# Sixteen value transfers, two x buffers, three moved operations, and the expert sum on VectorE

## The edit

The values are computed in plain token order, so the copy `xnT_v` goes, and 16 transfers of 64 KB, not 4 of 256 KB, put them in place. x has two buffers, each with its own semaphore, and the copy `x_keep` goes. Three operations move: SyncE's second `shift` ahead of the values and of x, ScalarE's second normalisation ahead of the first exponential of the next pair, TensorE's fourth expert ahead of the second row sums. VectorE multiplies and adds each expert into `acc` in one operation for each tile of 128 tokens, and GpSimd's `add_expert` goes.

```diff
 def load_x(p):
-    reuse(sp, xn_ready, p)
-    reuse(sp, x_kept, p)
-    sp.dma_start(xs[:, :, :], pair_of(x_pairs, p)).then_inc(x_loaded, 16)
+    reuse(sp, xn_ready, p - 1)
+    reuse(sp, x_added, p - 1)
+    sp.dma_start(xs[p % 2][:, :, :], pair_of(x_pairs, p)).then_inc(x_loaded[p % 2], 16)
...
 def values(p):
-    for i in (0, 2, 1, 3):
-        sp.dma_start(v_diag[p % 2][KB * i:KB * i + KB, :, :, :], v_tok[:, i, :, :]).then_inc(v_in, 16)
+    for q in range(P // KB):
+        for i in (0, 2, 1, 3):
+            sp.dma_start(v_diag[p % 2][KB * i:KB * i + KB, q, :, :], v_tok[KB * q:KB * q + KB, i, :, :]).then_inc(v_in, 16)
...
     # SyncE, step(p)
     front(p + 1)
+    shift(p, 1)
     values(p + 1)
     load_x(p + 2)
-    shift(p, 1)
     shift(p + 1, 0)
...
     # GpSimd: add_expert(p - 1, 0..5) leave step(p); residual reads xs[p % 2]
-    pool.tensor_tensor(acc[:, :, :], acc[:, :, :], y_w[:, e % 2, :, :], ALU.add).then_inc(combined, 1)
...
     # ScalarE, step(p): front_v and keep_x go
+    second_norm(p)
     exp(p + 1, 0)
-    second_norm(p)
     first_half(p)
...
     # VectorE, weigh(p, e)
-    reuse(dve, combined, E * p + e - 1)
-    nc.vector.tensor_tensor(y_w[:, e % 2, :, :], banks[e % len(banks)][:, :].rearrange("p (t c) -> p t c", t=TT),
-                            combine[:, :, e:e + 1].to_broadcast([P, TT, C]), ALU.mult).then_inc(weighted, 1)
+    if e:
+        dve.wait_ge(weighted, E * p + e)
+    else:
+        dve.wait_ge(base_ready, p + 1)
+    for t in range(TT):
+        last = nc.vector.scalar_tensor_tensor(acc[:, t, :], banks[e % len(banks)][:, t * C:t * C + C], combine[:, t, e:e + 1],
+                                              acc[:, t, :], ALU.mult, ALU.add)
+    last.then_inc(weighted, 1)
...
     # TensorE: front_v(p) reads xnT and no longer waits for xv_ready; step(p)
+    lower(f, 3)
     row_sums(p, 1)
-    lower(f, 3)
     max_rows(p + 1, 0)
     project(p)
```

More of the change, by code:

```diff
@@ L165, in layer_program @@
         bg_col = sb("bg_col", [8, 1])
-        xs = sb("xs", [P, TT, C])
-        x_keep = sb("x_keep", [P, TT, C])
+        xs = [sb(f"xs{n}", [P, TT, C]) for n in range(2)]
         x_res = sb("x_res", [P, TT, C])
@@ L177, in layer_program @@
         xnT = sb("xnT", [P, TOK])
-        xnT_v = sb("xnT_v", [P, TOK])
         q_parts = sb("q_parts", [P, 3, TOK], BF16)
@@ L220, in layer_program @@
         hidden = sb("hidden", [P, HIDS, TOK])
-        y_w = sb("y_w", [P, 2, TT, C])
         acc = sb("acc", [P, TT, C])
@@ L246, in layer_program @@
         w_split = sem("w_split")
-        x_loaded = sem("x_loaded")
-        x_kept = sem("x_kept")
+        x_loaded = [sem(f"x_loaded{n}") for n in range(2)]
         x_added = sem("x_added")
@@ L258, in layer_program @@
         xnT_ready = sem("xnT_ready")
-        xv_ready = sem("xv_ready")
         q_ps = sem("q_ps")
@@ L309, in layer_program @@
         weighted = sem("weighted")
-        combined = sem("combined")
         stored = sem("stored")
@@ L313, in layer_program @@
         NSP, NVP, NMP, NKP = 2 * NSU, 2 * NVU, 2 * NMAX, 2 * NKS
-        STACK_IN, SHIFT_IN = 16 * (2 * TERMS + 1), 16 * NR
+        STACK_IN, SHIFT_IN, V_IN = 16 * (2 * TERMS + 1), 16 * NR, 16 * G * (P // KB)
         NC_DMA, NWA_DMA, NW_DMA = 1, 2, 9
@@ L398, in store @@
             def store(p):
-                sp.wait_ge(combined, E * p + E)
+                sp.wait_ge(weighted, E * p + E)
                 sp.dma_start(pair_of(out_pairs, p), acc[:, :, :]).then_inc(stored, 16)
@@ L404, in step @@
                     front(p + 1)
+                shift(p, 1)
+                if p + 1 < PAIRS:
                     values(p + 1)
@@ L456, in residual @@
             def residual(p):
-                pool.wait_ge(x_kept, p + 1)
+                pool.wait_ge(x_loaded[p % 2], 16 * (p // 2 + 1))
                 reuse(pool, x2_ready, p)
[L460 to L468, removed]
-                pool.tensor_tensor(acc[:, :, :], acc[:, :, :], y_w[:, e % 2, :, :], ALU.add).then_inc(combined, 1)
+                pool.tensor_tensor(x_res[:, :, :], xs[p % 2][:, :, :], bp[:, None, :].to_broadcast([P, TT, C]), ALU.add).then_inc(x_added, 1)
             def add_keys(p, b, lo, hi):
@@ L491, in step @@
                 add_keys(p, 0, 4, NKS)
-                if prev:
-                    add_expert(p - 1, 0)
-                    add_expert(p - 1, 1)
                 if more:
                     add_keys(p, 1, 0, NKS)
-                if prev:
-                    add_expert(p - 1, 2)
                 if loads:
                     front_root(p + 2)
-                if prev:
-                    add_expert(p - 1, 3)
                 inverse_root(moments2, x2_moments, var_eps2[:, :], x2_var, rstd2[:, :], x2_rstd, center2[:, :], x2_center, p)
@@ L505, in step @@
                     residual(p + 1)
-                if prev:
-                    add_expert(p - 1, 4)
-                    add_expert(p - 1, 5)
             front_root(0)
@@ L521, in _ @@
                 step(p)
-            for e in range(E):
-                add_expert(PAIRS - 1, e)
         @block.scalar
@@ L534, in front_norm @@
             def front_norm(p):
-                act.wait_ge(x_loaded, 16 * p + 16)
+                act.wait_ge(x_loaded[p % 2], 16 * (p // 2 + 1))
                 reuse(act, xnT_ps, p)
-                normalise(xn, xs, rstd, center, x_center, p).then_inc(xn_ready, 1)
+                normalise(xn, xs[p % 2], rstd, center, x_center, p).then_inc(xn_ready, 1)
             def second_norm(p):
@@ L547, in front_x @@
                 nc.scalar.activation(xnT[:, :], up_ps[0][:, :], ACT.Copy).then_inc(xnT_ready, 1)
[L549 to L560, removed]
             def front_qk(p, n):
@@ L628, in step @@
                     front_qk(p + 1, 1)
-                    front_v(p + 1)
                 if prev:
                     weight_rows(f)
-                if more:
-                    keep_x(p + 1)
                 if prev:
@@ L666, in _ @@
             front_qk(0, 1)
-            front_v(0)
-            keep_x(0)
             act.wait_ge(bias_ps, 2)
@@ L706, in front_stats @@
             def front_stats(p):
-                dve.wait_ge(x_loaded, 16 * p + 16)
-                layernorm_stats(xs, stats, x_stats, moments, x_moments, p)
+                dve.wait_ge(x_loaded[p % 2], 16 * (p // 2 + 1))
+                layernorm_stats(xs[p % 2], stats, x_stats, moments, x_moments, p)
             def front_qk(p, n):
@@ L723, in front_v @@
                 dve.wait_ge(v_ps, p + 1)
-                reuse(dve, v_in, 16 * G * p)
+                reuse(dve, v_in, V_IN * p)
                 by_head = v_tok[:, :, :, :].rearrange("p n t c -> p (n t c)")
@@ L965, in front_v @@
                 pe.wait_ge(qk_rest, 2 * p + 1)
-                pe.wait_ge(xv_ready, p + 1)
                 for t in range(TT):
-                    last = mm(up_ps[1][:, t * C:t * C + C], xnT_v[:, t * P:t * P + P], wa[:, 2 * C:3 * C], start=True, stop=True)
+                    last = mm(up_ps[1][:, t * C:t * C + C], xnT[:, t * P:t * P + P], wa[:, 2 * C:3 * C], start=True, stop=True)
                 last.then_inc(v_ps, 1)
@@ L1039, in value @@
                 if u == 0:
-                    pe.wait_ge(v_in, 16 * G * (p + 1))
+                    pe.wait_ge(v_in, V_IN * (p + 1))
                     pe.wait_ge(y_ready, 2 * p + 1) if b else reuse(pe, xl_ready, p)
@@ L1206, in step @@
                     maxima(p + 1, 0, 5, NMAX)
-                row_sums(p, 1)
                 if prev:
                     lower(f, 3)
+                row_sums(p, 1)
                 if more:
```

## The computation

```python
x = x + attn(layernorm(x))            # q, k, v; rope by head index; causal softmax; W_proj
h = layernorm(x)
gate_logits = h @ Wg + bg
topk_w, topk_idx = top_k(gate_logits, 2); topk_w = softmax(topk_w)
combine = sum(one_hot(topk_idx, 6) * topk_w[..., None], axis=-2)
y = gelu(h @ W1[e] + b1[e]) @ W2[e] + b2[e]          # for each expert e
out = x + sum_e combine[:, e] * y[e]
```

## The kernel as it stood

| | |
|---|---|
| median of 3 runs | 548.11 us (548.05 to 551.67) |
| profiled execution | 544.45 us, span 542.6 us, mean granted TensorE clock 0.933 |
| busy | PE 75%, PEld 52%, DVE 55%, ACT 50%, POOL 49% |
| GpSimd adds weighted experts (L469) | 61.7 us in 48, mean 1285 ns |
| GpSimd sums over keys (L484) | 107.9 us in 120 and 31.4 us in 15 |
| VectorE weighs experts (L845) | 30.9 us in 45, mean 686 ns |
| ScalarE permutes xnT (L553), keeps x (L560) | 9.0 us and 4.9 us, 8 each |
| chain that ended last, largest parts | PE down L1124 8%, DMA q_stack<-maxT 7%, DVE neg_max L736 6%, POOL p_sum L484 6% |

### One profiled run, no edit

The page is one execution under the profiler, slowest core; times in us unless marked ns, Lnnn a source line. Parts: engine busy times, 40 slices in busy tenths (PEclk is TensorE's granted clock), DMA queues, the critical chain, the costliest instruction groups (busy, mean ns, idle before and its releaser), DMA issues.

```text
span 542.6 us, 16367 instructions
## 1 busy us (share of the span) xinstructions
PE 408.3 (75%) x7007; PEld 281.4 (52%) x7007; DVE 301.0 (55%) x688; ACT 273.2 (50%) x377; POOL 264.0 (49%) x285
## 2 busy tenths in 40 slices
PE   2446374978879777979778787878888877788886
PEld 1223242455646556555646555555646555466676
DVE  4457164845757374835766374836666375546422
ACT  2315032837285645737376536737276636356451
POOL 5517163543664285643763285624663476321314
PEclk9999565999899998899999989999889999699989
DMA  7652800190016400280018301380018100000000
GB/s 208 149 76 80 139 3 13 53 165 2 4 31 155 64 2 20 79 153 2 3 31 173 45 4 32 90 129 3 4 31 174 25 2 24 2 4 3 19 2 19
DMA packets 31313, 30.09 MB, mean 55 GB/s; under 512 B 2805, under 2 KB 26888, under 8 KB 31112
## 3 DMA queue, kind: packets, MB, share of 16 engines
q1 hardware_dynamic: 31240, 29.04, 25.9%
HBM read 4.52 MB, written 2.10 MB: 12 GB/s over the span
## 4 chain that ended last, share of the span: by engine, by line
PE 38%; DVE 15%; ACT 15%; issue 9%; POOL 9%; DMA 9%; SPq 5%; POOLq 0%; ACTq 0%; DVEq 0%
PE down L1124 8%; DMA q_stack<-maxT 7%; DVE neg_max L736 6%; POOL p_sum L484 6%; PE up L1112 6%; ACT xn L531 3%; SPq L366 3%; ACT L586 3%; ACT probs L586 3%; PE att L1046 2%; PE max L988 2%; PE max L996 2%; PE att L1063 2%; PE up L958 2%; PE down L1099 2%
## 5 line engine op out<-in xcount | busy, mean ns | idle before, releaser
L484 POOL TENSOR_TENSOR p_sum<-p_sum,probs 128x256 f32<-128x256 f32 (+2 forms) x120 | 107.9, 899 | 87.9 <-ACT probs L586 74.0
L736 DVE TENSOR_REDUCE neg_max<-max 128x4 f32<-128x1024 f32 (+3 forms) x93 | 97.2, 1045 | 48.5 <-PE max L996 48.4
L586 ACT ACTIVATE probs<-score 128x1024 f32<-128x1024 f32 (+1 forms) x80 | 75.1, 939 | 79.7 <-PE score L1029 79.3
L1124 PE MATMUL down<-w_sb,hidden 128*128 128x128 f32 x720 | 97.5, 292 | 3.2 <-ACT hidden L592 3.2
L1124 PEld LDWEIGHTS down<-w_sb,hidden 128*128 128x128 f32 x720 | 90.1, 203 | 12.5 <-ACT hidden L592 8.6
L592 ACT ACTIVATE hidden<-up,b_col 128x512 f32<-128x512 f32 x87 | 58.9, 687 | 58.0 <-PE up L1112 57.6
L469 POOL TENSOR_TENSOR acc<-acc,y_w 128x512 f32<-128x512 f32 x48 | 61.7, 1285 | 54.3 <-DVE y_w L845 54.3
L845 DVE TENSOR_TENSOR y_w<-down,combine 128x512 f32<-128x512 f32 x45 | 30.9, 686 | 79.8 <-PE down L1124 79.8
L484 POOL TENSOR_TENSOR p_sum<-probs 128x896 f32<-128x896 f32 x15 | 31.4, 2095 | 78.9 <-ACT probs L586 78.9
L1046 PE MATMUL att<-probs,v_diag 128*32 128x256 f32 (+7 forms) x1024 | 56.2, 309 | 10.7 <-ACT probs L586 9.6
L1046 PEld LDWEIGHTS att<-probs,v_diag 128*32 128x32 f32 x1024 | 31.0, 112 | 36.1 <-issue 16.5
(11 more groups left out here) (149 smaller groups left out, 649.1 us busy)
## 6 DMA issues: line engine op xcount, KB each, us to landing
v_diag<-v_tok SPq DMA_DIRECT2D x32, 256.0 KB, 6.9
q_stack<-q_parts SPq DMA_DIRECT2D x48, 128.0 KB, 2.4
k_stack<-k_parts SPq DMA_DIRECT2D x48, 128.0 KB, 2.4
xs<-L_attn_x SPq DMA_DIRECT2D x8, 256.0 KB, 7.9
layer_out<-acc SPq DMA_DIRECT2D x8, 256.0 KB, 2.3
q_stack<-q_stack SPq DMA_DIRECT2D x8, 128.0 KB, 2.8
w_f<-L_ffn_W SPq DMA_DIRECT2D x1, 768.0 KB
w_sb<-L_ffn_W SPq DMA_DIRECT2D x1, 768.0 KB
```

The costliest lines, as they stand in the source:

```text
L484: pool.tensor_tensor(total, sofar, new, ALU.add).then_inc(key_sums, 1)
L586: nc.scalar.activation(probs[:, u, :, 0:WIDTHS[u]], score_ps[:, :, 0:WIDTHS[u]], ACT.Exp, scale=SCALE).then_inc(exps, 1)
L736: nc.vector.tensor_reduce(neg_max[:, b * NQ + qt, :].rearrange("p (r m) -> p r m", r=NR)[:, :, m:m + n], banks[u % len(banks)][:, :, 0:n * ...
L1124: last = mm(banks[e % len(banks)][:, t * C:t * C + C], hidden[:, (e * CH + c) % HIDS, t * P:t * P + P], w2_sb[:, e * CH + c, :], start=(c ...
```

## A guess before measuring

A chain hopping between engines was taken to bound each step, no engine being full. Net 4.5 us in each of about seven steps, 31.5 us, plus one in the tail, about 33 us, gave 515 us, range 502 to 530.

## On the chip

The kernel now needs 1.3% more time.

The changed kernel takes 554.98 us (551.13 to 557.88, 19 runs) where the kernel before takes 548.0 us (544.73 to 554.1, 19 runs). The ratio is 1.0127, with a 95% interval of 1.0099 to 1.0156: slower by a little over 1%. I had forecast 515 us.

A forecast was written before the change was run, and what follows sets the result against it.

The forecast's parts named there:

- Sooner scores, 2.6 us a step: TensorE before the second sequence's first score unit: row-maxima transfer issued ahead of values and x removes the idle time, 2.6 us.
- Late x, charged with 0.3 us a step: SyncE's queue: x issued behind sixteen value issues, its statistics may wait 1 to 3 us; partly hidden, 0.3 us lost.
- Projection sooner by 1.6 us: TensorE: expert matmuls fill the 2.02 us wait for GpSimd's key sum, VectorE's last cut shortens; projection starts 1.6 us sooner.
- Value matmul without the copy, 0.6 us: Value matmul comes sooner without the permuting copy of xnT, but VectorE is busy there: 0.6 us gained.
- Normalising ahead of the exponential, 0.5 us: Normalisation placed ahead of the exponential: 0.5 us gained a step.
- Expert sum on VectorE, 0.5 us a step: Four narrow accumulations cost about 1.0 us against one 0.69 us multiply; two of six near the chain: 0.5 us lost.
- The tail, 1 us gained: Tail of the kernel, without one GpSimd addition of 1.27 us: one more us gained.
- the strongest way to lose: x so late that VectorE's statistics delay the maxima 5 us or more a step, plus slower accumulations: 555 us; slower 0.03.

## Looking back

### Why the prediction was wrong

The main cause of the measured slowdown is that x arrives too late. Two parts of the change bring this about together. The transfer of the second row maxima stands in front of the values and x, and SyncE idles 4.35 us until the maxima are there. Then 16 value transfers, where 4 took 2.55 us, take 10.80 us to issue. x stands behind both, and VectorE waits for it: 32.0 us in 8 times. With x issued ahead of the values and nothing else changed the kernel takes 528.8 us and not 555.0: 26 us from one transfer's place in the queue. With the maxima transfer in front but 4 value transfers and the permuting copy back, and x behind them, it takes 530.4 us. With 16 value transfers and the maxima transfer put back behind them and x, VectorE waits for x 7.9 us in all, and it is the maxima that come late (578.3 us).

Of the 40 us between the forecast (515) and the measured time (555), 26 go when x is issued ahead of the values, another 7.5 when the fourth expert is put back behind the row sums as well (521.3 us), and 6 are left.

- **Sooner scores, 2.6 us a step: right.** The maxima transfer, issued ahead of the values, brings the scores at 4.28 us behind its issue and not 6.88. Over the whole span TensorE's wait for it fell from 22.3 to 5.6 us, 16.7 us where 2.6 us in seven steps make 18.2. With the transfer put back behind the 16 issues the kernel takes 578.3 us, so the move was needed with this many transfers.
- **Late x, charged with 0.3 us a step: this step failed.** The forecast saw that 16 issues take 10 us (10.80 measured) and that the statistics might wait 1 to 3 us (3.61 measured in one step of the trace), and then called most of it hidden. It left out that SyncE would also idle for the maxima. The wait is not hidden. VectorE does the statistics of x and then a maximum; TensorE's next matmuls for the maxima wait for that maximum, and the last score unit and its exponential stand behind those matmuls. In that step TensorE idled 4.22 us, the granted clock, 1.00 in this stretch of the kernel before, fell to a mean of 0.88, and the stretch took 29.01 us where 23.53 us were taken with x on time. That is 5.5 us in this step. From one second maxima copy to the next the six steps that load x took 2.1 to 8.5 us more than with x issued first, 371.4 us for 341.7 together. The forecast had named a late x as the strongest way to lose, but with 5 us or more of waiting a step; here 3.6 us and the lower clock did it. The 26 us are 3.7 us in each of seven steps, for the 0.3 charged.
- **Projection sooner by 1.6 us: mis-sized, and given back.** With x on time the projection starts 26.39 us behind the issue of the maxima transfer, 30.23 before: 3.84 us sooner, 1.2 beside the 2.6 of the scores. With the fourth expert put back behind the row sums it is 27.63 us, so the 1.2 us are the expert's. But the expert matmuls that now fill TensorE's 2 us wait for GpSimd used to fill the one for VectorE's reciprocal and multiply. The new idle time in front of the projection is 2.13 us; the projection then takes 1.68 us where it took 1.16 before, and the next expert 3.10 where it took 1.95. With that one operation put back (and x first) the kernel takes 521.3 us against 528.8. In the two profiled executions, which lie 10.7 us apart, 6.4 us are in the tail: there TensorE waits 2.34 us in front of the projection and not 0.36, and behind that the clock is at 0.79 to 0.89 for 30 us and not at 1.00. The intervals of the two ratios, 0.9457 to 0.9566 and 0.9575 to 0.9662, just miss each other, and they come from two chips; so the direction is shown, the size of 7 us less surely.
- **Value matmul without the copy, 0.6 us: not there.** The value matmul no longer waits for the copy (0.35 us in one step of the kernel before), but in both kernels VectorE takes up its result only when a maximum in front of it is done. The stretch from `x_h` (ScalarE's copy behind the second normalisation) to the next maxima transfer takes 21.50 us, 21.30 before. With the copy and the 4 transfers back the kernel takes 530.4 us, against 528.8 without them and with x first.
- **Normalising ahead of the exponential, 0.5 us: not there.** From projection to `x_h` it is 9.7 us before and 10.5 after. The normalisation does start sooner, 1.3 us behind its last input where it was 2.3. But the exponential and its table load, 2.3 us of ScalarE, now stand between it and `x_h`: `x_h` starts 1.2 us behind the end of the matmuls that it reads, where it followed them at once. Both orders put the same work ahead of `x_h`. No kernel was run with this move alone taken back, so its price in time is open, as is that of the second x buffer.
- **Expert sum on VectorE, 0.5 us a step: the wrong size, and no matter.** Four narrow accumulations take 1.13 us (1.0 forecast). Yet with the sum back on GpSimd the kernel takes 555.7 us for 555.0, and 529.6 for 528.8 with x on time. GpSimd's 61.7 us of additions went out of the kernel and brought nothing measurable. One of them stretched VectorE's last cut of the maxima to 1.20 us; the cut takes 0.19 us without it, and that shows in the time as little.
- **The tail, 1 us gained: the other way.** From the last maxima copy to the end it is 62.9 us before, 65.5 in the changed kernel and 60.5 with x first and the fourth expert put back.

With x on time the seven steps between the second maxima copies take 404.4 us, 422.8 before: 2.6 us a step, where 4.5 was forecast with x already charged. The medians lie 20 us apart (548.8 to 528.8); the two profiled executions only 12.6, as the start and the tail take back 5.8 of those 18.4 us.

The Trainium skill, Perfetto Trace Analysis, section "What 'DMA-bound' means", says that where the issuing sequencer's track is solid with slices, that window is the making of descriptors and not the moving of data. The trace agrees that the window is not the moving: 16 issues stand shoulder to shoulder for 10.80 us, an issue takes about the same at 64 KB as at 256 KB, and from issue to landing it is a median of 2.0 us for 64 KB and 6.9 for 256. The same page, section "DMA Optimizations", says that splitting transfers may let work be done sooner when the DMA engines are largely idle. They were (their queue had a 19.6% share of them), and each piece landed fast; but the last of the 16 landed some 12.2 us behind the first issue, where the last of the 4 took some 8.9 (estimates from the issues and the median landings), and the split made what stood behind it late.

### What to carry to other kernels

Read an issuing queue like an engine: here an issue held it for 0.59 us at 64 KB and 0.61 at 256 KB, so splitting a transfer delayed everything behind it, and the order of issue should follow who needs what first. A transfer that must wait for its data also holds up what is behind it: 4.35 us here. When a small wait appears on an engine that others follow in order, charge it in full, and add what TensorE's lower clock costs behind the idle time, unless the trace shows work that can pass. An operation moved to fill one gap leaves another; look at what it was covering before counting the gain.

### What the runs showed of the hardware

I had not expected the size of the clock's part. With x late the stretch of a step from the issue of the second maxima transfer to the second row sums holds about the same matmuls as with x on time (442 and 446 records) but 22.50 us of TensorE's busy time for 20.33, at a mean clock of 0.88 for 1.00. In the tail TensorE stood at 0.79 to 0.89 for three stretches of 10 us behind 2 us more of idle time in front of the last projection, where the kernel with the fourth expert back behind the row sums held 1.00. That is one profiled execution of each kernel, so that the idle time is the reason is likely and not shown. An issue on SyncE's queue took a median of 0.59 us at 64 KB and 0.61 us at 256 KB, so the 16 together took four times as long as the 4.
